# Attention of a four-block transformer on one core: PSUM split as three single and two double banks, weighing in one piece

## The chip, the cores and the metric

The kernel runs on one core of a Trainium2 chip. The metric is the device time of one launch in microseconds (us); the median of the runs is the time of a kernel.

## What is computed

The input x is [2, 1024, 288] in fp32. Four blocks follow one another: a transformer block with attention and MLP, a rotation in a 64-dimensional subspace, a transformer block with a mixture of experts, and a third transformer block. Their attention is the same in form:

```python
q, k, v = (qkv[0], qkv[1], qkv[2])
attn = jax.nn.softmax(jnp.einsum('bhqd,bhkd->bhqk', q, k) * HD ** (-0.5), axis=-1)
o = jnp.einsum('bhqk,bhkd->bhqd', attn, v)
```

There are 16 heads of 18 dimensions and 1024 positions. With three layers and two batch entries, the attention phase runs six times.

## The kernel before

The program is a list of blocks, each with an instruction stream for every engine, ordered by semaphores. `build` runs, for each layer and batch entry, `qkv_phase`, `attention_phase` and `project_phase`, then the MLP. Only `attention_phase` (L1084 to L1300) matters here.

It works on pairs of heads (PAIRS = 8); the two heads of a pair lie in partitions 0 to 63 and 64 to 127. A softmax needs the maximum of each row of scores. So scores are made twice. The **row pass** (`rows`, L1119) makes them with queries on partitions, 128 queries by 1024 keys for both heads, in two halves of 512 keys; DVE takes the maxima (L1222, one reduce for each half, both heads at once). After 8 tiles DVE joins the halves (`nm`, L1228), POOL splits the maxima into two parts (L1240, L1242), PE turns them (`turn_maxima`, L1129, matmul at L1134), ACT copies them out (`mpT`, L1210) and SP's DMAs put them beside the queries (L1262). The **column pass** (`score`, L1137) makes scores again with keys on partitions, the maxima subtracted in the product; ACT takes the exponential into `pr` (L1203), and the **weighing** (`weigh`, L1148) multiplies it with the values into `o_ps`, where eight key tiles accumulate. ACT copies `o_ps` out (L1196), and DMAs, DVE's reciprocal (L1214) and POOL's product (L1247) divide by the sums.

The order on PE is written out by hand in slots (L1166 to L1184). In slot s the row pass works on tile s, the column pass on tile s - 11 (BEHIND), the weighing on tile s - 13 (WEIGH_LAG = 2). There are 64 tiles and 77 slots. The order within a slot is: two scores, row scores of half 0, first half of the weighing, a score, row scores of half 1, a score, second half of the weighing, and, once in eight slots, the turning of the maxima. ACT takes the four exponentials of a slot in order, DVE the two reduces.

PSUM has eight banks of 512 fp32 columns for each partition. Here `row_ps` is two double banks, one for each half of the keys; `col_ps` is three single banks in rotation, which also serve the turned maxima; `o_ps` is one. The waits that matter:

```python
pe.wait_ge(rowmax.sem, rowmax.at(2 * (n - 1) + half + 1))   # L1122: reduce of tile n-1, same half
pe.wait_ge(col_free.sem, col_free.at(n - 2))                # L1143: exponential of entry n-3
pe.wait_ge(col_free.sem, col_free.at(entry(c, 3) + 1))      # L1153: weighing, exponentials of its tile
```

An engine takes its instructions in order, so what stands behind a waiting one waits too. A weighing matmul has fp32 operands and shows as two records for each of its four column groups.

Of the kernel before, what the change touches and what calls it, by code (L numbers as in the profile page):

```python
# [5 lines left out]
F32 = mybir.dt.float32  # L6
# [62 lines left out]
def build(nc, x_in, out, w):  # L69
    top = ExitStack()  # L70
    with top:
# [1012 lines left out]
        def attention_phase(l, b, mem, val, oT):  # L1084

            with ExitStack() as ctx:
# [7 lines left out]
                nm = sb(f"nm{l}{b}", [P, 2, TB], ctx=ctx)  # L1094
                mp = sb(f"mp{l}{b}", [P, 2, 2, TB], F32R, ctx=ctx)
                mpT = sb(f"mpT{l}{b}", [4 * TB, P], F32R, ctx=ctx)
                row_ps = [bank(f"row_ps{l}{b}{i}", ctx, (P, 2, 512)) for i in range(2)]
                col_ps = [bank(f"cps{l}{b}{i}", ctx) for i in range(3)]
                o_ps = bank(f"o_ps{l}{b}", ctx)
                PAIRS = H // 2  # L1100
                ROWS = TB * PAIRS
# [2 lines left out]
                WEIGH_LAG = 2  # L1104
                SLOTS = ROWS + BEHIND + WEIGH_LAG

                def entry(c, e):

                    return 4 * c + e + min(PAIRS, (c + LAG + TB - 1) // TB)

                def turn_entry(p):

                    return p + max(0, 4 * (TB * p - LAG + 1))

                def turned_pair(s):

                    return s // TB - 1 if s % TB == 0 and 0 < s // TB <= PAIRS else None

                def rows(pe, n, half, first):  # L1119
                    p, t = n // TB, n % TB  # L1120
                    if n > 0:
                        pe.wait_ge(rowmax.sem, rowmax.at(2 * (n - 1) + half + 1))  # L1122
                    for h in (first, 1 - first):
                        r = 64 * h
                        mm = pe.matmul(row_ps[half][:, h, :], qs[r:r + KD, p, t * P:t * P + P],  # L1125
                                       ks[r:r + KD, p, half * 512:half * 512 + 512], start=True, stop=True)
                    mm.then_inc(rowscores.sem, 1)

                def turn_maxima(pe, p):  # L1129
                    n = turn_entry(p)  # L1130
                    pe.wait_ge(max_step.sem, max_step.at(2 * p + 2))
                    if n > 2:
                        pe.wait_ge(col_free.sem, col_free.at(n - 2))
                    pe.transpose(col_ps[n % 3][0:4 * TB, 0:P], mp[:, :, :, :].rearrange("p h i t -> p (h i t)").bitcast(F32),  # L1134
                                 ident[:, :]).then_inc(col_filled.sem, 1)

                def score(pe, c, e):  # L1137
                    p, kt, qh, h = c // TB, c % TB, e // 2, e % 2
                    n, r = entry(c, e), 64 * h
                    if kt == 0 and e == 0:  # L1140
                        pe.wait_ge(max_rows_in.sem, max_rows_in.at(32 * (p + 1)))
                    if n > 2:
                        pe.wait_ge(col_free.sem, col_free.at(n - 2))  # L1143
                    pe.matmul(col_ps[n % 3][:, :], ks[r:r + KA, p, kt * P:kt * P + P],  # L1144
                              qs[r:r + KA, p, qh * 512:qh * 512 + 512], start=True, stop=True
                              ).then_inc(col_filled.sem, 1)

                def weigh(pe, c, part):  # L1148
                    p, kt = c // TB, c % TB
                    if kt == 0 and part == 0:  # L1150
                        return
                    if part == 0 or kt == 0:
                        pe.wait_ge(col_free.sem, col_free.at(entry(c, 3) + 1))  # L1153
                    if kt == 0 and p > 0:
                        pe.wait_ge(o_copied.sem, o_copied.at(p))
                    cols = slice(0, 512) if kt == 0 else slice(256 * part, 256 * part + 256)
                    for j in range(4):
                        mm = pe.matmul(o_ps[32 * j:32 * j + 32, cols], val[:, kt, 2 * p + j % 2, :], pr[:, c % 3, j, cols],  # L1158
                                       start=kt == 0, stop=part == 1 and kt == TB - 1)
                    if part == 1:  # L1160
                        mm.then_inc(weighed.sem, 1)

                with nc.Block() as block:
                    @block.tensor
                    def _(pe):
                        for s in range(SLOTS):  # L1166
                            c, v = s - BEHIND, s - BEHIND - WEIGH_LAG
                            if 0 <= c < ROWS:
                                score(pe, c, 0)
                                score(pe, c, 1)  # L1170
                            if s < ROWS:
                                rows(pe, s, 0, 0)
                            if 0 <= v < ROWS:
                                weigh(pe, v, 0)
                            if 0 <= c < ROWS:
                                score(pe, c, 2)
                            if s < ROWS:
                                rows(pe, s, 1, 1)
                            if 0 <= c < ROWS:
                                score(pe, c, 3)  # L1180
                            if 0 <= v < ROWS:
                                weigh(pe, v, 1)
                            if turned_pair(s) is not None:
                                turn_maxima(pe, turned_pair(s))  # L1184

                    @block.scalar
                    def _(act):
                        act.preload_act_table(ACT.Exp)
                        for s in range(SLOTS + 1):
                            c, v = s - BEHIND, s - BEHIND - WEIGH_LAG - 1  # L1190
                            if v >= 0 and v % TB == TB - 1:
                                p = v // TB
                                act.wait_ge(weighed.sem, weighed.at(TB * (p + 1)))
                                if p > 1:
                                    act.wait_ge(normalised.sem, normalised.at(p - 1))
                                act.activation(o_sb[:, p % 2, :], o_ps[:, :], ACT.Copy).then_inc(o_copied.sem, 1)  # L1196
                            if 0 <= c < ROWS:
                                if c > 2:
                                    act.wait_ge(weighed.sem, weighed.at(c - 2))
                                for e in range(4):  # L1200
                                    n = entry(c, e)
                                    act.wait_ge(col_filled.sem, col_filled.at(n + 1))
                                    act.activation(pr[:, c % 3, e, :], col_ps[n % 3][:, :], ACT.Exp).then_inc(col_free.sem, 1)  # L1203
                            p = turned_pair(s)
                            if p is not None:
                                n = turn_entry(p)
# [3 lines left out]
                                act.activation(mpT[:, :], col_ps[n % 3][0:4 * TB, 0:P], ACT.Copy).then_inc(col_free.sem, 1)  # L1210

                    def invert(dve, p):
                        dve.wait_ge(sums_in.sem, sums_in.at(64 * (p + 1)))
# [2 lines left out]
                    @block.vector  # L1216
                    def _(dve):
                        for s in range(ROWS):
                            p, t = s // TB, s % TB
                            for half in range(2):  # L1220
                                dve.wait_ge(rowscores.sem, rowscores.at(2 * s + half + 1))
                                dve.tensor_reduce(mx[:, p % 2, :, t, half], row_ps[half][:, :, :], AX_X, ALU.max  # L1222
                                                  ).then_inc(rowmax.sem, 1)
                            if t == TB - 1:
                                dve.wait_ge(rowmax.sem, rowmax.at(2 * s + 2))
# [32 lines left out]
                    def _(sp):  # L1258
# [29 lines left out]
                rowscores.passed(2 * ROWS)  # L1288
                rowmax.passed(2 * ROWS)
                max_step.passed(2 * PAIRS)  # L1290
                max_found.passed(PAIRS)
                col_filled.passed((4 * TB + 1) * PAIRS)
                col_free.passed((4 * TB + 1) * PAIRS)
# [520 lines left out]
```

## Time and profile before

| | us |
|---|---|
| median of 3 runs | 3065.37 (3064.13 to 3066.14) |
| the profiled execution | 3063.61 |
| its span | 3061.8 |
| PE busy | 2536.5 (83%) |
| DVE busy | 1975.6 (65%) |
| ACT busy | 1301.2 (42%) |

The span is the time from the first to the last instruction; the sum is made against the profiled execution's own time, 1.8 us under the median. Busy shares are means over phases with different limits.

### The profile page before, as it was taken

What the parts mean: (1) busy time and instruction counts of PE and PEld (TensorE: products, weight loads), DVE (VectorE), ACT (ScalarE), POOL (GpSimd) and SP (SyncE); (2) the same over time, 40 slices, a digit from 0 to 9 for tenths busy, and PEclk for the clock granted to TensorE, in tenths of its full rate; (3) what the DMA queues carried; (4) which work ended last, traced back from release to release, by engine and by line L of the source; (5) the groups of instructions that cost most, each with busy time, mean ns of one, the idle gap of its engine ahead of it and who ended that gap; (6) DMA issues with size and microseconds to landing.
All of it is one profiled execution on the core that took longest, in us unless ns stands there. A gap on an engine that the chain in (4) does not pass through costs nothing. (4 is left out here: it accounts for less than half of the span.)

```text
span 3061.8 us, 49753 instructions
## 1 busy us (share of the span) xinstructions
PE 2536.5 (83%) x18390; PEld 1690.0 (55%) x18390; DVE 1975.6 (65%) x3852; ACT 1301.2 (42%) x2643; POOL 152.0 (5%) x298
## 2 busy tenths in 40 slices
PE   6467579978985987997898588989896897799678
PEld 3346353354334965335433388989895333533378
DVE  1467569747948546983794565454657993799364
ACT  1000038834873113783487311111114584478421
POOL 0000000010000000001000000000001001100000
PEclk9965589987996998998799699999998798889789
DMA  4100000000001000000000110010000000000100
GB/s 146 46 1 0 3 7 9 17 8 1 13 20 39 0 17 9 9 14 11 1 13 20 39 39 19 20 40 0 1 14 12 5 13 16 1 6 17 50 1 31
DMA packets 49385, 55.97 MB, mean 18 GB/s; under 512 B 24170, under 2 KB 38716, under 8 KB 48913
## 3 DMA queue, kind: packets, MB, share of 16 engines
q1 hardware_dynamic: 49202, 53.51, 6.2%
q8 instruction: 119, 1.95, 0.3%
q14 instruction: 64, 0.52, 0.1%
HBM read 49.50 MB, written 2.75 MB: 17 GB/s over the span
## 5 line engine op out<-in xcount | busy, mean ns | idle before, releaser
L1222 DVE TENSOR_REDUCE mx<-row_ps 128x2 f32<-128x1024 f32 x768 | 918.6, 1221 | 78.7 <-PE row_ps L1125 74.6
L1203 ACT ACTIVATE pr<-cps 128x512 f32<-128x512 f32 x1536 | 826.0, 600 | 162.3 <-PE cps L1144 139.2
L1125 PE MATMUL row_ps<-ks,qs 54*128 54x512 f32 x1536 | 472.0, 497 | 50.5 <-DVE mx L1222 44.9
L1144 PE MATMUL cps<-qs,ks 56*128 56x512 f32 x1536 | 505.5, 489 | 6.5 <-ACT pr L1203 2.9
L1158 PE MATMUL o_ps<-pr,val 128*32 128x256 f32 (+1 forms) x5760 | 484.4, 411 | 0.0
L1144 PEld LDWEIGHTS cps<-qs,ks 56*128 56x128 f32 x1536 | 211.9, 191 | 338.8 <-ACT pr L1203 271.5
L1460 ACT ACTIVATE g<-up 128x512 f32<-128x512 f32 (+1 forms) x240 | 133.3, 555 | 557.5 <-PE up L789 550.1
L787 PE MATMUL up<-hh,w1h 128*128 (+1 forms) x864 | 250.5, 290 | 66.3 <-DVE w L716 66.3
L1125 PEld LDWEIGHTS row_ps<-ks,qs 54*128 54x128 f32 x1536 | 193.6, 207 | 126.8 <-DVE mx L1222 118.3
L1483 PE MATMUL dn<-w2h,gh 128*128 128x288 f32 x864 | 255.4, 296 | 0.0
L1484 PE MATMUL dn<-w2l,gh 128*128 128x288 f32 x864 | 255.0, 295 | 0.0
L1485 PE MATMUL dn<-w2h,gl 128*128 128x288 f32 x864 | 254.2, 294 | 0.0
L1158 PEld LDWEIGHTS o_ps<-pr,val 128*32 128x32 f32 x5760 | 116.3, 108 | 244.7 <-issue 152.2
L787 PE MATMUL up<-hl,w1h 128*128 (+1 forms) x864 | 249.6, 289 | 0.0
L787 PE MATMUL up<-hh,w1l 128*128 (+1 forms) x864 | 249.4, 289 | 0.0
L787 PEld LDWEIGHTS up<-hh,w1h 128*128 128x128 f32 x864 | 171.0, 198 | 67.9 <-DVE w L716 67.9
L1492 DVE SCALAR_TENSOR_TENSOR ym<-dn,cw,gate_b 128x288 f32<-128x288 f32 x96 | 49.7, 518 | 221.3 <-PE dn L1486 221.3
L787 PEld LDWEIGHTS up<-hl,w1h 128*128 128x128 f32 x864 | 171.1, 198 | 0.0
L787 PEld LDWEIGHTS up<-hh,w1l 128*128 128x128 f32 x864 | 170.7, 198 | 0.0
L1485 PEld LDWEIGHTS dn<-w2h,gl 128*128 128x128 f32 x864 | 162.7, 188 | 0.0
L1484 PEld LDWEIGHTS dn<-w2l,gh 128*128 128x128 f32 x864 | 162.4, 188 | 0.0
L1483 PEld LDWEIGHTS dn<-w2h,gh 128*128 128x128 f32 x864 | 162.1, 188 | 0.0
(254 smaller groups left out, 3287.2 us busy)
## 6 DMA issues: line engine op xcount, KB each, us to landing
inv_b<-inv_d SPq DMA_DIRECT2D x192, 64.0 KB, 2.0
w2r<-in_fc_w SPq DMA_DIRECT2D x6, 1296.0 KB
w1r<-in_fc_w SPq DMA_DIRECT2D x12, 576.0 KB
wa<-in_ada_w SPq DMA_DIRECT2D x6, 864.0 KB
wv<-in_rot_W SPq DMA_DIRECT2D x3, 1536.0 KB
sums<-o_sb SPq DMA_DIRECT2D x192, 2.0 KB, 1.7
wqr<-in_qkv_w SPq DMA_DIRECT2D x6, 432.0 KB
w1r<-in_fc_w SPq DMA_DIRECT2D x18, 144.0 KB
```

The lines of the kernel that those rows point to most:

```text
L787: pe.matmul(out_ap, a(s), b(s), start=n == 0, stop=False)
L1125: mm = pe.matmul(row_ps[half][:, h, :], qs[r:r + KD, p, t * P:t * P + P], ks[r:r + KD, p, half * 512:half * 512 + 512], start=True, stop=True)
L1144: pe.matmul(col_ps[n % 3][:, :], ks[r:r + KA, p, kt * P:kt * P + P], qs[r:r + KA, p, qh * 512:qh * 512 + 512], start=True, stop=True).then ...
L1158: mm = pe.matmul(o_ps[32 * j:32 * j + 32, cols], val[:, kt, 2 * p + j % 2, :], pr[:, c % 3, j, cols], start=kt == 0, stop=part == 1 and kt ...
L1203: act.activation(pr[:, c % 3, e, :], col_ps[n % 3][:, :], ACT.Exp).then_inc(col_free.sem, 1)
L1222: dve.tensor_reduce(mx[:, p % 2, :, t, half], row_ps[half][:, :, :], AX_X, ALU.max).then_inc(rowmax.sem, 1)
L1460: act.activation(g[:, q % 2, 0:size[q], :].rearrange("p i c -> p (i c)"), up_ps[q][:, 0:size[q] * CH], ACT.Gelu_apprx_tanh).then_inc(gelu_ ...
L1483: pe.matmul(o, gh[:, k, f, tok], w2h[:, f, :], start=f == 0, stop=False)
L1484: pe.matmul(o, gh[:, k, f, tok], w2l[:, f, :], start=False, stop=False)
L1485: pe.matmul(o, gl[:, k, f, tok], w2h[:, f, :], start=False, stop=False)
L1492: dve.scalar_tensor_tensor(y[:, i, :], dn_ps[i][:, 0:C], cw[:, n, ex:ex + 1], gate_b[:, l, 1, b, :], ALU.mult, ALU.mult).then_inc(gated.se ...
```

## The change

`row_ps` becomes three single banks in rotation, `col_ps` two double banks. The row matmuls of a slot are four pieces m = 4n to 4n + 3, each with its own wait, on the reduce of piece m - 3, and its own signal; DVE takes four reduces of 512 elements in place of two of 1024. The column pass fills a double bank with both heads before it signals, and ACT takes two exponentials of 1024 elements in place of four of 512. The weighing is one piece of 512 columns at the slot's end. The order in a slot is: scores of both heads for query half 0, row pieces 0 and 1, scores for query half 1, row pieces 2 and 3, weighing, and the turning where there is one.

```diff
-                row_ps = [bank(f"row_ps{l}{b}{i}", ctx, (P, 2, 512)) for i in range(2)]
-                col_ps = [bank(f"cps{l}{b}{i}", ctx) for i in range(3)]
+                row_ps = [bank(f"row_ps{l}{b}{i}", ctx) for i in range(3)]
+                col_ps = [bank(f"cps{l}{b}{i}", ctx, (P, 2, 512)) for i in range(2)]
...
-                def rows(pe, n, half, first):
+                def rows(pe, n, half):
                     p, t = n // TB, n % TB
-                    if n > 0:
-                        pe.wait_ge(rowmax.sem, rowmax.at(2 * (n - 1) + half + 1))
-                    for h in (first, 1 - first):
-                        r = 64 * h
-                        mm = pe.matmul(row_ps[half][:, h, :], qs[r:r + KD, p, t * P:t * P + P],
-                                       ks[r:r + KD, p, half * 512:half * 512 + 512], start=True, stop=True)
-                    mm.then_inc(rowscores.sem, 1)
+                    for h in range(2):
+                        r, m = 64 * h, 4 * n + 2 * half + h
+                        if m > 2:
+                            pe.wait_ge(rowmax.sem, rowmax.at(m - 2))
+                        pe.matmul(row_ps[m % 3][:, :], qs[r:r + KD, p, t * P:t * P + P],
+                                  ks[r:r + KD, p, half * 512:half * 512 + 512], start=True, stop=True
+                                  ).then_inc(rowscores.sem, 1)
...
+                def scores(pe, c, qh):
+                    p, kt, n = c // TB, c % TB, entry(c, qh)
...
+                    if n > 1:
+                        pe.wait_ge(col_free.sem, col_free.at(n - 1))
+                    for h in range(2):
+                        r = 64 * h
+                        mm = pe.matmul(col_ps[n % 2][:, h, :], ks[r:r + KA, p, kt * P:kt * P + P],
+                                       qs[r:r + KA, p, qh * 512:qh * 512 + 512], start=True, stop=True)
+                    mm.then_inc(col_filled.sem, 1)
+
+                def weigh(pe, c):
                     p, kt = c // TB, c % TB
...
+                    pe.wait_ge(col_free.sem, col_free.at(entry(c, 1) + 1))
                     if kt == 0 and p > 0:
                         pe.wait_ge(o_copied.sem, o_copied.at(p))
...
+                        mm = pe.matmul(o_ps[32 * j:32 * j + 32, :], val[:, kt, 2 * p + j % 2, :], pr[:, c % 3, j, :],
+                                       start=kt == 0, stop=kt == TB - 1)
+                    mm.then_inc(weighed.sem, 1)
...
                             if 0 <= c < ROWS:
-                                score(pe, c, 0)
-                                score(pe, c, 1)
+                                scores(pe, c, 0)
                             if s < ROWS:
-                                rows(pe, s, 0, 0)
+                                rows(pe, s, 0)
+                            if 0 <= c < ROWS:
+                                scores(pe, c, 1)
+                            if s < ROWS:
+                                rows(pe, s, 1)
                             if 0 <= v < ROWS:
-                                weigh(pe, v, 0)
...
+                                weigh(pe, v)
...
-                                for e in range(4):
-                                    n = entry(c, e)
+                                for qh in range(2):
+                                    n = entry(c, qh)
                                     act.wait_ge(col_filled.sem, col_filled.at(n + 1))
-                                    act.activation(pr[:, c % 3, e, :], col_ps[n % 3][:, :], ACT.Exp).then_inc(col_free.sem, 1)
+                                    act.activation(pr[:, c % 3, 2 * qh:2 * qh + 2, :], col_ps[n % 2][:, :, :], ACT.Exp
+                                                   ).then_inc(col_free.sem, 1)
...
-                            for half in range(2):
-                                dve.wait_ge(rowscores.sem, rowscores.at(2 * s + half + 1))
-                                dve.tensor_reduce(mx[:, p % 2, :, t, half], row_ps[half][:, :, :], AX_X, ALU.max
+                            for e in range(4):
+                                m = 4 * s + e
+                                dve.wait_ge(rowscores.sem, rowscores.at(m + 1))
+                                dve.tensor_reduce(mx[:, p % 2, e % 2, t, e // 2:e // 2 + 1], row_ps[m % 3][:, :], AX_X, ALU.max
                                                   ).then_inc(rowmax.sem, 1)
```

The turned maxima use the double banks in the same rotation, and the counts of the semaphores follow.

## Rows read from the trace of the kernel before

**Rows 1.** The page: span, busy time, and two groups of part 5.
```profile
span 3061.8 us, 49753 instructions
...
PE 2536.5 (83%) x18390; PEld 1690.0 (55%) x18390; DVE 1975.6 (65%) x3852; ACT 1301.2 (42%) x2643; POOL 152.0 (5%) x298
...
L1222 DVE TENSOR_REDUCE mx<-row_ps 128x2 f32<-128x1024 f32 x768 | 918.6, 1221 | 78.7 <-PE row_ps L1125 74.6
L1203 ACT ACTIVATE pr<-cps 128x512 f32<-128x512 f32 x1536 | 826.0, 600 | 162.3 <-PE cps L1144 139.2
```

**Rows 2.** Busy time by stretch: middle, head and tail of the first attention phase.
```profile
core 0: us, PE busy (x) PEld busy (x) DVE busy (x) ACT busy (x) POOL busy (x), PEclk, DMA share, GB/s
504.91:525.53 20.62, 20.52 (x187) 7.67 (x185) 19.54 (x19) 17.86 (x35) 1.70 (x3) 1.00 0.05 15
436.30:463.00 26.70, 18.89 (x54) 7.29 (x55) 26.10 (x24) 3.22 (x5) 0.42 (x2) 0.56 0.01 1
599.30:625.90 26.60, 26.09 (x243) 10.38 (x235) 0.71 (x4) 23.43 (x46) 2.98 (x4) 1.00 0.09 23
```

**Rows 3.** Timeline of POOL, maxima of two successive pairs: start us, us, engine.
```profile
496.51 0.20 POOL L1240 CAST mp<-nm 128x16 fp32r<-128x16 f32 x1 [20.10 <-DVE nm L1228]
...
517.13 0.20 POOL L1240 CAST mp<-nm 128x16 fp32r<-128x16 f32 x1 [4.05 <-DVE nm L1228]
```

**Rows 4.** Timeline of a half slot in the middle: reduces, scores, row scores, weighing.
```profile
541.62 4.95 DVE L1222 TENSOR_REDUCE mx<-row_ps 128x2 f32<-128x1024 f32 x4
...
544.56 0.50 PE L1144 MATMUL cps<-qs,ks 56*128 56x512 f32 x2
...
544.90 0.40 PE L1125 MATMUL row_ps<-ks,qs 54*128 54x512 f32 x2
...
545.23 0.64 PE L1158 MATMUL o_ps<-pr,val 128*32 128x256 f32 x8
...
545.80 0.50 PE L1144 MATMUL cps<-qs,ks 56*128 56x512 f32 x1
```

**Rows 5.** Timeline of the head: reduces, and row scores that wait for them.
```profile
436.86 4.62 DVE L1222 TENSOR_REDUCE mx<-row_ps 128x2 f32<-128x1024 f32 x4 [4.27 <-PE row_ps L1125]
...
438.14 0.50 PE L1125 MATMUL row_ps<-ks,qs 54*128 54x512 f32 x2 [1.09 <-DVE mx L1222]
...
439.27 0.62 PE L1125 MATMUL row_ps<-ks,qs 54*128 54x512 f32 x2 [0.63 <-DVE mx L1222]
...
440.41 0.80 PE L1125 MATMUL row_ps<-ks,qs 54*128 54x512 f32 x2 [0.51 <-DVE mx L1222]
```

**Rows 6.** Durations of the reduces: of 1024 elements, of 32.
```profile
L1222 DVE TENSOR_REDUCE mx<-row_ps x768: 1171/1226/1228, 436.9 to 2826.9; 128x2 f32<-128x1024 f32 x192
...
L1228 DVE TENSOR_REDUCE nm<-mx x48: 185/186/189, 455.1 to 2828.2; 128x16 f32<-128x32 f32 x48
```

**Rows 7.** Timeline of PE where weighing is in one piece today.
```profile
509.70 0.50 PE L1144 MATMUL cps<-qs,ks 56*128 56x512 f32 x1
...
510.13 1.06 PE L1158 MATMUL o_ps<-pr,val 128*32 128x512 f32 x8
...
511.13 0.50 PE L1144 MATMUL cps<-qs,ks 56*128 56x512 f32 x2
```

**Rows 8.** Timeline around a transpose of the maxima (L1134).
```profile
497.94 0.28 PE L1134 MATMUL cps<-ident,mp 128*32 128x128 f32 x1
...
498.15 0.72 PE L1144 MATMUL cps<-qs,ks 56*128 56x512 f32 x2
...
498.50 0.62 PE L1125 MATMUL row_ps<-ks,qs 54*128 54x512 f32 x2
...
499.15 1.23 DVE L1222 TENSOR_REDUCE mx<-row_ps 128x2 f32<-128x1024 f32 x1 [0.44 <-PE row_ps L1125]
```

**Rows 9.** Two stretches by window, columns as in rows 2.
```profile
2330.00:2340.00 10.00, 6.94 (x47) 5.98 (x47) 7.77 (x20) 7.13 (x18) 1.32 (x2) 1.00 0.00 0
440.00:450.00 10.00, 6.90 (x18) 2.59 (x18) 10.00 (x10) 0.00 (x0) 0.00 (x0) 0.50 0.01 2
```

More of the change, by code:

```diff
@@ L1131, in turn_maxima @@
                     pe.wait_ge(max_step.sem, max_step.at(2 * p + 2))
-                    if n > 2:
-                        pe.wait_ge(col_free.sem, col_free.at(n - 2))
-                    pe.transpose(col_ps[n % 3][0:4 * TB, 0:P], mp[:, :, :, :].rearrange("p h i t -> p (h i t)").bitcast(F32),
+                    if n > 1:
+                        pe.wait_ge(col_free.sem, col_free.at(n - 1))
+                    pe.transpose(col_ps[n % 2][0:4 * TB, 0, 0:P], mp[:, :, :, :].rearrange("p h i t -> p (h i t)").bitcast(F32),
@@ L1135, in turn_maxima @@
                                  ident[:, :]).then_inc(col_filled.sem, 1)
[L1137 to L1140, printed above, removed]
+                def scores(pe, c, qh):
+                    p, kt, n = c // TB, c % TB, entry(c, qh)
+                    if kt == 0 and qh == 0:
                         pe.wait_ge(max_rows_in.sem, max_rows_in.at(32 * (p + 1)))
[L1142 to L1146, printed above, removed]
@@ L1148, in weigh @@
-                def weigh(pe, c, part):
+                    if n > 1:
+                        pe.wait_ge(col_free.sem, col_free.at(n - 1))
+                    for h in range(2):
[4 more added lines that the diff above has]
+                def weigh(pe, c):
@@ L1149, in weigh @@
                     p, kt = c // TB, c % TB
[L1150 to L1153, printed above, removed]
+                    pe.wait_ge(col_free.sem, col_free.at(entry(c, 1) + 1))
                     if kt == 0 and p > 0:
                         pe.wait_ge(o_copied.sem, o_copied.at(p))
-                    cols = slice(0, 512) if kt == 0 else slice(256 * part, 256 * part + 256)
@@ L1157, in weigh @@
                     for j in range(4):
[L1158 to L1161, printed above, removed]
+                        mm = pe.matmul(o_ps[32 * j:32 * j + 32, :], val[:, kt, 2 * p + j % 2, :], pr[:, c % 3, j, :],
+                                       start=kt == 0, stop=kt == TB - 1)
@@ L1168, in _ @@
                             if 0 <= c < ROWS:
-                                score(pe, c, 0)
-                                score(pe, c, 1)
+                                scores(pe, c, 0)
                             if s < ROWS:
-                                rows(pe, s, 0, 0)
-                            if 0 <= v < ROWS:
-                                weigh(pe, v, 0)
[L1175 to L1182, printed above, removed]
+                                rows(pe, s, 0)
[3 more added lines that the diff above has]
+                                rows(pe, s, 1)
+                            if 0 <= v < ROWS:
+                                weigh(pe, v)
                             if turned_pair(s) is not None:
@@ L1209, in _ @@
                                     act.wait_ge(max_rows_in.sem, max_rows_in.at(32 * p))
-                                act.activation(mpT[:, :], col_ps[n % 3][0:4 * TB, 0:P], ACT.Copy).then_inc(col_free.sem, 1)
+                                act.activation(mpT[:, :], col_ps[n % 2][0:4 * TB, 0, 0:P], ACT.Copy).then_inc(col_free.sem, 1)
                     def invert(dve, p):
@@ L1287, in _ @@
                             spread(p)
-                rowscores.passed(2 * ROWS)
-                rowmax.passed(2 * ROWS)
+                rowscores.passed(4 * ROWS)
+                rowmax.passed(4 * ROWS)
                 max_step.passed(2 * PAIRS)
                 max_found.passed(PAIRS)
-                col_filled.passed((4 * TB + 1) * PAIRS)
-                col_free.passed((4 * TB + 1) * PAIRS)
+                col_filled.passed((2 * TB + 1) * PAIRS)
+                col_free.passed((2 * TB + 1) * PAIRS)
                 weighed.passed(ROWS)
```

8 lines of the change are left out of this document (4 added, 4 removed).

## Prediction

> **What bounds the kernel now.** I read the page first, then the stretches by window, then single slots of attention in the timeline. The execution spans 3061.8 us with PE busy for 83% of it, and its two costliest groups are the row pass's maxima on DVE (768 reduces) and the exponentials on ACT (1536) [rows 1]. Both belong to the attention phase, which runs six times. One such phase lasts 189.6 us from its first row matmul (436.3) to its last weighing (625.9), and has three parts: a head in which only the row pass runs, a middle in which each slot holds column scores, row scores and weighing, and a tail of column scores and weighing alone [rows 2]. Of the 64 row slots, 0 to 12 are the head (column scores join in 11 and 12) and 13 to 63, 51 slots, the middle; 13 more make the tail.
>
> In the middle, two marks one pair of heads (8 slots) apart stand 20.62 us apart [rows 3], so a slot takes 2.58 us; in those 20.62 us PE is busy 20.52, DVE 19.54, ACT 17.86, and the clock is 1.00, the upper of its levels [rows 2]. The timeline of a half slot shows why: scores start at 544.56, row scores at 544.90, weighing at 545.23, the next scores at 545.80, that is 1.24 us per half and 2.48 per undisturbed slot, with no gap in PE [rows 4]. Four reduces take 4.95 there, 1.24 apart, so DVE merely keeps PE's pace. When its data are ready it is faster: in the head, each freed bank pair lets PE start its next row scores, at 438.14, 439.27 and 440.41, so reduces are 1.13 apart although one lasts 1.226 [rows 5, 6]; consecutive ones overlap a little. So **PE's order of work bounds the middle, DVE the head.** The other phases are not touched, and pay nothing.
>
> **The change, part by part.** *Reduces.* 4 of 512 elements replace 2 of 1024. A reduce of 32 elements lasts 0.186 us, one of 1024 1.226 [rows 6]: 1.048 ns per element, so one of 512 lasts 0.186 + 480 x 0.00105 = 0.69. Back to back, the spacing of 1.13 less 512 elements gives 0.595, and four of them 2.38 us a slot, against 2.26 now.
>
> *PE's work.* From ends of matmuls [rows 4]: weighing to scores 545.87 to 546.30, about 0.43; scores to row scores 545.06 to 545.30, 0.24. The weighing in one piece exists already, once per pair: the score before it ends at 510.20, the eight records of weighing at 511.19, which is 0.99, and the next scores at 511.63, 0.44 [rows 7]. A slot's bare work becomes 0.99 + 0.44 + 3 x 0.24 = 2.15 instead of 2.48; 0.33 is saved, since PE changes to and from weighing once and not twice.
>
> *The new waits.* This is where it is decided. The row matmuls of a slot are pieces 0 to 3, in three banks, so piece 3 takes the bank of piece 0 of the same slot, and waits until that reduce is over. Today each half has its own bank pair, freed by the reduce of the slot before, long done. Behind piece 3, in PE's order, stand the whole weighing, then the next slot's scores, then its piece 0. Going round once:
> - piece 0's reduce: 0.69
> - its end to the waiting row matmul's start: 0.05 (a reduce of 1.23 from 436.86, then 438.14) [rows 5, 6]
> - that matmul, weights not loaded ahead: 0.50 [rows 5]
> - weighing in one piece: 0.99 [rows 7]
> - scores: 0.44 [rows 7]
> - the next piece 0: 0.24 [rows 4]
> - to its reduce: 0.03 (ends 499.12, reduce at 499.15) [rows 8]
>
> Sum 2.94 us a slot, more than PE's work (2.15) and DVE's (2.38); PE stands still for about 0.8 in each. Once in eight slots the transpose of the maxima stands in the same chain; between weighing and scores it adds 0.22 (497.94 to 498.15, its start to the scores' start) [rows 8], or 0.03 a slot: 2.97.
>
> *Exponentials.* 2 of 1024 replace 4 of 512. Today 826.0 us for 1536 are 0.54 each [rows 1], 2.15 a slot; merged they cost at most that. The two double banks are refilled once an exponential is done, and in 2.97 us two of at most 1.08 leave room: cost nothing in the middle, under the chain's cover. The gating of the weighing on exponentials of two slots before stays off the path too. SP's and POOL's work per pair is unchanged, and three slots of lag at 2.97 give its transfers more time than now.
>
> *Sum of a phase.* Head: 13 x (2.38 - 2.26) = +1.6. Middle: 51 x (2.97 - 2.58) = +19.9. Tail: ACT at up to 2.16 a slot instead of 26.6 / 12 = 2.2, PE 1.67; I take -1.5 of bounds 0 and -4 (both engines at their sum of savings, 0.33 a slot over 13). Together +20.0 us, and six phases +120. The profiled execution took 3063.6, the median is 3065.4, so 1.8 more: **3185 us**.
>
> Unknown prices, with both ends. The load and matmul of piece 3: 0.50 by the waiting row, no less than 0.24 if weights could be loaded ahead, which the wait on the weight load itself excludes; I keep 0.50. Weighing to scores: 0.44 in every row I read, 0.24 if it were like the change from scores to rows; that end is -0.2 x 51 x 6 = -61 us. The upper end is the next paragraph's.
>
> A step where page and row differ: reduces with ready data start 1.13 apart and last 1.226 [rows 5, 6], and I go by this. The Trainium skill ("VectorE: DVE Perf Modes", The DRAIN you can't avoid) says that the next operation does not start until the pipeline is empty; by that, four reduces would take 4 x 0.70 = 2.80. The trace speaks against it.
>
> **The rivals.**
> 1. *Reduces of 512 don't overlap*: spacing 0.70, 2.80 a slot. That is still under 2.94, so only the head pays, 13 x 0.42 x 6 = +33: 3218. For it: in the middle they don't overlap today; but there the data come late. 8%.
> 2. *The clock falls.* PE waits 0.8 of 2.94 us. In the head, at PE busy 6.90 of 10, it is at 0.50, the lower level (1.2 GHz); yet another stretch with 6.94 of 10 has 1.00 [rows 9]. At the lower level a waiting row matmul takes 0.80 instead of 0.50 [rows 5], 1.6 times as long; PE's 2.17 of the chain times 1.6 is 3.5, the chain 4.2. Were a third of the middle so, 17 x 1.25 x 6 = +128: about 3313. 7%. The Trainium skill ("TensorE: Matmul & The Clock Gate", The HAM clock gate) says that activity releases the throttle, which speaks for a PE that speeds up again soon after it is slow and full.
> 3. *The other side: piece 3 does not bind*, as three rotating banks suggest. Then the slower of PE's work and DVE's sets the slot, 2.38 + 0.03, and the middle gains 51 x 0.17 = 8.7, less 1.6 in the head, plus 1.5 in the tail: -8.6 x 6 = -52, 3014. It decides from a chain of 2.58 down, so the seven terms would have to be 0.36 shorter together; the two that are not array work sum to 0.08. Against it stands that each term has a row. The Trainium skill ("Perfetto Trace Analysis", Optimizing Tensor Performance) says that groups should rotate through banks and that larger matmuls are more efficient; the second half is my 0.33. 6%.
> 4. *It does not do what it says*: the wait on piece 0's reduce is met before PE arrives, and PE's savings go to waits elsewhere, so slots stay at 2.58: 3065. 2%.
>
> **How the numbers follow.** The forecast has 77%. Its range goes from -61 (3124) to rival 1 plus some 3 us per phase for the slots after the head, which run at the lower clock until PE is full (3235); I give 3130 to 3235. Rivals 2, 3 and 4 lie outside it with 15%, and about 5% of the rest. Faster by over 0.2% (what a measurement of this kernel can tell): rival 3, 0.06. Within 0.2%: 0.02. Slower: 0.92.
>
> **What would show it.** In the profile after: row slots of 2.94 in the middle, pairs 23.8 apart instead of 20.62; weight loads of row_ps waiting for DVE about 0.6 to 0.8 us once in each slot; weighing as eight records of 1.06 together; reduces of about 0.69, 1536 of them; PE's busy share in the middle near three quarters at clock 1.00; the head near 2.38 a slot. Wrong: pairs under 20.6 apart, or waits of PE that end with ACT and not DVE, or granted clocks under 1.00 in the middle.

## The result, and the profile after

The changed kernel takes 3182.38 us, the median of four runs (3179.64 to 3197.4), against 3065.76 for the kernel before in the same comparison. The ratio is 1.0385, with a 95% interval of 1.0358 to 1.0413. The profiled executions took 3182.68 and 3063.61 us, a difference of 119.1. Executions of one kernel also differ ahead of attention, where in some traces below many of the 48 matmuls of L602 last 1.06 us and not 0.59 and attention starts up to 21 us later, so the time inside the six attention phases is given beside the medians.

The page of the changed kernel; the reduces and exponentials of before are in [rows 1]:

```profile
span 3180.9 us, 44377 instructions
...
PE 2599.8 (82%) x15702; PEld 1725.8 (54%) x15702; DVE 2010.8 (63%) x4620; ACT 1225.0 (39%) x1875; POOL 151.3 (5%) x298
...
L1215 DVE TENSOR_REDUCE mx<-row_ps 128x1 f32<-128x512 f32 x1536 | 947.9, 683 | 175.9 <-PE row_ps L1125 175.1
L1194 ACT ACTIVATE pr<-cps 128x1024 f32<-128x1024 f32 x768 | 743.6, 1022 | 297.1 <-PE cps L1145 296.9
L1125 PE MATMUL row_ps<-ks,qs 54*128 54x512 f32 x1536 | 588.1, 502 | 100.1 <-DVE mx L1215 92.9
L1125 PEld LDWEIGHTS row_ps<-ks,qs 54*128 54x128 f32 x1536 | 261.0, 208 | 343.5 <-DVE mx L1215 317.6
...
L1145 PEld LDWEIGHTS cps<-qs,ks 56*128 56x128 f32 x1536 | 156.8, 193 | 327.7 <-ACT pr L1194 257.0
```

Two groups of weight loads (PEld) on the page of the kernel before:

```profile
L1144 PEld LDWEIGHTS cps<-qs,ks 56*128 56x128 f32 x1536 | 211.9, 191 | 338.8 <-ACT pr L1203 271.5
...
L1125 PEld LDWEIGHTS row_ps<-ks,qs 54*128 54x128 f32 x1536 | 193.6, 207 | 126.8 <-DVE mx L1222 118.3
```

DVE has 1536 reduces of 0.683 us. They are busy for 948 us where it was 919 [rows 1], 29 us more in all, so the reduces' own work can't be where 119 us went. The weight loads of `row_ps` have 343.5 us of idle time ahead of them, 317.6 of it ended by a reduce, where the kernel before has 118.3. The waits of the weight loads of `cps` that end with ACT are as long as before (257.0 and 271.5). They lie beside the weighing: at 543.16 in the timeline below the load has been idle for 0.84 us, while PE's matmuls have no gap there.

The first attention phase by window (middle, head, tail; the columns are the window and its length, then PE, PEld, DVE, ACT and POOL busy, the granted clock, DMA share and GB/s), and below it two successive marks of POOL, one pair of heads apart, as in [rows 2, 3]:

```profile
500.60:524.32 23.72, 21.24 (x130) 8.18 (x129) 20.24 (x35) 16.28 (x19) 1.69 (x3) 1.00 0.04 13
435.90:468.00 32.10, 30.88 (x66) 15.34 (x67) 31.12 (x53) 5.78 (x7) 0.42 (x2) 0.55 0.00 1
620.20:644.60 24.40, 22.14 (x149) 6.27 (x149) 0.95 (x4) 21.43 (x24) 2.97 (x4) 1.00 0.11 25
```

```profile
525.94 0.20 POOL L1233 CAST mp<-nm 128x16 fp32r<-128x16 f32 x1 [5.71 <-DVE nm L1221]
...
549.64 0.20 POOL L1233 CAST mp<-nm 128x16 fp32r<-128x16 f32 x1 [5.77 <-DVE nm L1221]
```

A pair takes 23.70 us and not 20.62, so 2.96 a slot against 2.58. The tail, from the last reduce to the last weighing, takes 24.4 instead of 26.6. The whole phase lasts 208.7 (436.2 to 644.9) instead of 189.6. Over the six phases the trace has 1258.7 against 1142.5, so 116 of the 119 us are inside attention: the heads cost 10 us more, the middles 122 more, and the tails 16 less.

The timeline of the middle shows the chain. Columns are start, duration, engine, and in brackets the idle time and what ended it:

```profile
540.99 2.48 DVE L1215 TENSOR_REDUCE mx<-row_ps 128x1 f32<-128x512 f32 x4 [0.45 <-PE row_ps L1125]
541.03 0.40 PE L1125 MATMUL row_ps<-ks,qs 54*128 54x512 f32 x1
541.74 0.18 PEld L1125 LDWEIGHTS row_ps<-ks,qs 54*128 54x128 f32 x1 [0.75 <-DVE mx L1215]
541.74 0.50 PE L1125 MATMUL row_ps<-ks,qs 54*128 54x512 f32 x1 [0.31 <-DVE mx L1215]
...
542.17 1.06 PE L1155 MATMUL o_ps<-pr,val 128*32 128x512 f32 x8
...
543.16 0.19 PEld L1145 LDWEIGHTS cps<-qs,ks 56*128 56x128 f32 x2 [0.84 <-ACT pr L1194]
543.16 0.50 PE L1145 MATMUL cps<-qs,ks 56*128 56x512 f32 x2
...
543.50 0.40 PE L1125 MATMUL row_ps<-ks,qs 54*128 54x512 f32 x2
...
543.94 2.48 DVE L1215 TENSOR_REDUCE mx<-row_ps 128x1 f32<-128x512 f32 x4 [0.46 <-PE row_ps L1125]
...
544.68 0.18 PEld L1125 LDWEIGHTS row_ps<-ks,qs 54*128 54x128 f32 x1 [0.75 <-DVE mx L1215]
```

The four reduces of a slot start at 540.99. The row matmul of piece 2 ends at 541.43 and PE has nothing it may do: the load for piece 3 starts at 541.74, 0.06 after the reduce of piece 0 (540.99 + 0.69) is over. Then weighing from 542.17, scores at 543.16, the next piece 0 and 1 at 543.50 to 543.90, and the next slot's reduces at 543.94, 2.95 after the last. In both slots shown DVE idles for 0.45 or 0.46, PE's weight loads for 0.75 and its matmuls for 0.31, the last two until a reduce ends.

### The profile page after: what moved, and what is told of

The parts are those of the page before. It is cut to its first block and busy times, and to the rows that moved or that the text cites. A ratio compares the mean times of both kernels' runs of the same rounds, so it can differ in the third digit from the quotient of the medians.

```text
span 3180.9 us, 44377 instructions
## 1 busy us (share of the span) xinstructions
PE 2599.8 (82%) x15702; PEld 1725.8 (54%) x15702; DVE 2010.8 (63%) x4620; ACT 1225.0 (39%) x1875; POOL 151.3 (5%) x298
## 5 line engine op out<-in xcount | busy, mean ns | idle before, releaser
L1215 DVE TENSOR_REDUCE mx<-row_ps 128x1 f32<-128x512 f32 x1536 | 947.9, 683 | 175.9 <-PE row_ps L1125 175.1
L1194 ACT ACTIVATE pr<-cps 128x1024 f32<-128x1024 f32 x768 | 743.6, 1022 | 297.1 <-PE cps L1145 296.9
L1125 PE MATMUL row_ps<-ks,qs 54*128 54x512 f32 x1536 | 588.1, 502 | 100.1 <-DVE mx L1215 92.9
L1125 PEld LDWEIGHTS row_ps<-ks,qs 54*128 54x128 f32 x1536 | 261.0, 208 | 343.5 <-DVE mx L1215 317.6
L1155 PE MATMUL o_ps<-pr,val 128*32 128x512 f32 x3072 | 415.3, 616 | 0.5
L1145 PE MATMUL cps<-qs,ks 56*128 56x512 f32 x1536 | 378.1, 471 | 11.9 <-ACT pr L1194 11.9
L1145 PEld LDWEIGHTS cps<-qs,ks 56*128 56x128 f32 x1536 | 156.8, 193 | 327.7 <-ACT pr L1194 257.0
L1313 PE MATMUL pp<-wp,oT 64*128 64x288 f32 x768 | 109.3, 448 | 66.4 <-PEq L1159 66.4
```

Source lines behind the costliest of these rows:

```text
L1125: pe.matmul(row_ps[m % 3][:, :], qs[r:r + KD, p, t * P:t * P + P], ks[r:r + KD, p, half * 512:half * 512 + 512], start=True, stop=True).th ...
L1145: mm = pe.matmul(col_ps[n % 2][:, h, :], ks[r:r + KA, p, kt * P:kt * P + P], qs[r:r + KA, p, qh * 512:qh * 512 + 512], start=True, stop=True)
L1155: mm = pe.matmul(o_ps[32 * j:32 * j + 32, :], val[:, kt, 2 * p + j % 2, :], pr[:, c % 3, j, :], start=kt == 0, stop=kt == TB - 1)
L1194: act.activation(pr[:, c % 3, 2 * qh:2 * qh + 2, :], col_ps[n % 2][:, :, :], ACT.Exp).then_inc(col_free.sem, 1)
L1215: dve.tensor_reduce(mx[:, p % 2, e % 2, t, e // 2:e // 2 + 1], row_ps[m % 3][:, :], AX_X, ALU.max).then_inc(rowmax.sem, 1)
L1313: mm = pe.matmul(ps[2 * (i % 2) + qh][:, 0:C], oT[r:r + 64, p, i * P:i * P + P], wp[r:r + 64, p, :], start=p == 0, stop=p == H // 2 - 1)
```

## The experiments

Eleven kernels ran. A slot's time is the distance of POOL's marks by eight; an undisturbed slot is one without a transpose of the maxima, read from the reduces. The last column is the time from the first row matmul to the last weighing, over the six attention phases of the profiled execution; the one before it shows when the first of them starts. The median of the kernel before was 3063.99 to 3067.64 beside the experiments.

| kernel | median, us | first phase starts | six phases, us |
|---|---|---|---|
| before | 3065.76 | 436.3 | 1142.5 |
| changed | 3182.38 | 436.2 | 1258.7 |
| changed, piece 3 behind the weighing | 3117.4 | 455.1 | 1177.6 |
| changed, weighing in two halves | 3080.28 | 452.2 | 1149.0 |
| before, one-piece weighing | 3142.82 | 435.4 | 1211.8 |
| the same, scores and rows behind it | 3119.1 | 457.2 | 1181.1 |
| before, four reduces | 3074.02 | 436.5 | 1151.9 |
| before, three row banks | 3086.42 | 436.2 | 1167.2 |
| before, four row banks | 3078.3 | 457.6 | 1152.8 |
| changed, half of each reduce | 3051.35 | 445.3 | 1122.2 |
| changed, half of the weighing | 3185.15 | 436.2 | 1250.4 |
| before, more PE work in the head | 3101.4 | 449.4 | 1176.2 |
| changed, more PE work in the head | 3225.04 | 457.6 | 1299.8 |

A fourth row bank in the changed kernel would be the direct test of the wait, but 4 + 4 + 1 banks are more than the eight of PSUM; so the experiments move the terms of the chain.

**Piece 3 behind the weighing.** In the changed kernel:

```diff
                             if s < ROWS:
-                                rows(pe, s, 1)
+                                rows(pe, s, 1, (0,))
                             if 0 <= v < ROWS:
                                 weigh(pe, v)
+                            if s < ROWS:
+                                rows(pe, s, 1, (1,))
```

> The changed kernel with row piece 3 behind the weighing and not ahead of it. Theory (the chain from piece 0's reduce through piece 3 and the weighing to the next piece 0): the reduce now runs beside the weighing, the chain breaks, a middle slot falls from 2.94 us to some 2.55 undisturbed and 2.7 on average, 3090 to 3115 us. Rival A (four reduces with their fixed parts are the bound): DVE's work is the same, no change, 3175 to 3190. Rival B (the column pass in two double banks makes PE wait for ACT): no change either, 3175 to 3190.

Measured: 3117.4 us (3094.08 to 3119.48), ratio to before 1.0136 (1.0078 to 1.0194). That is 65 us less than the changed kernel, and 81 less inside attention, by an order of PE alone; the banks, reduces and exponentials are the same. The average slot is 2.71, as expected, but an undisturbed one is 2.70 and not 2.55, and the median is 2 us above the expected range. PE's timeline shows which chain took over:

```profile
544.57 0.50 PE L1125 MATMUL row_ps<-ks,qs 54*128 54x512 f32 x1
...
545.85 0.49 PE L1125 MATMUL row_ps<-ks,qs 54*128 54x512 f32 x1
546.27 1.07 PE L1155 MATMUL o_ps<-pr,val 128*32 128x512 f32 x8
547.27 0.49 PE L1125 MATMUL row_ps<-ks,qs 54*128 54x512 f32 x1
```

Piece 3 starts at 544.57 and ends at 545.07. Piece 2 of the next slot takes the same bank, and waits until the reduce of piece 3 is over; it starts at 545.85. Behind it stands the weighing (546.27), and behind that piece 3 again (547.27): 2.70. The sum with the terms of the prediction is 0.03 + 0.69 + 0.05 + 0.50 + 0.99 + 0.44 = 2.70. So the rivals fell, which forecast no change; the theory had named one chain where there are two.

**The weighing in two halves**, in the changed kernel: 256 columns between pieces 1 and 2 and 256 at the end, with the first key tile of eight in one piece at the end, as in the kernel before:

```diff
+                            if 0 <= v < ROWS:
+                                weigh(pe, v, 0)
...
-                                weigh(pe, v)
+                                weigh(pe, v, 1)
```

> The changed kernel with the weighing in two halves again, the first between row pieces 1 and 2. Theory: only half of the weighing stands between piece 3 and the next piece 0, so the chain is 0.43 us shorter, less than PE's work of 2.48, and the slot falls to 2.5 to 2.62, 3065 to 3090 us. Rival A (four reduces): no change, 3175 to 3190. Rival B (double column banks): no change, 3175 to 3190.

Measured: 3080.28 us (3069.2 to 3093.42), ratio 1.0037 (1.001 to 1.0064). That is 102 us less than the changed kernel. POOL's marks:

```profile
535.93 0.20 POOL L1240 CAST mp<-nm 128x16 fp32r<-128x16 f32 x1 [4.45 <-DVE nm L1228]
...
556.87 0.20 POOL L1240 CAST mp<-nm 128x16 fp32r<-128x16 f32 x1 [4.55 <-DVE nm L1228]
```

They are 20.94 apart, 2.62 a slot. The one-piece weighing, in these banks, is nearly the whole loss. The new banks with four reduces and two exponentials cost the rest: 13 us by the medians (3080.28 less the 3067.64 of the kernel before beside it), 6 inside attention, where the heads and middles cost 10 and 16 us more than before and the tails 20 less.

**The one-piece weighing on the banks of before**, nothing else changed:

```diff
-                                weigh(pe, v, 0)
...
-                                weigh(pe, v, 1)
+                                weigh(pe, v)
```

> The kernel before with the weighing in one piece at the slot's end and nothing else changed (two double row banks, three single column banks, two reduces). Theory: the row pass has a bank pair freed a slot before, so the chain of the changed kernel is not there; what is left is that ACT empties its three column banks while PE weighs for 0.99 us, and the scores behind wait for it: slots of about 2.67, 3110 to 3135 us. Rival A (reduces): PE's saved work is a gain, slot at 2.3, under 3020. If the one piece itself were the whole cost in any banks: 3182.

Measured: 3142.82 us (3132.18 to 3166.35), ratio 1.0266 (1.0209 to 1.0322), 8 us above the upper end of what was expected; the tail of a phase, 30.8 us for 26.6, had not been thought of. Inside attention the loss is 69 us, half in the middles and half in the tails; the last phase's tail took 42.4, with the granted clock at 0.64 in it, which is 12 of the 69. The timeline:

```profile
536.50 1.07 PE L1154 MATMUL o_ps<-pr,val 128*32 128x512 f32 x8
...
537.50 0.50 PE L1144 MATMUL cps<-qs,ks 56*128 56x512 f32 x2
...
538.09 1.09 ACT L1196 ACTIVATE pr<-cps 128x512 f32<-128x512 f32 x2 [0.60 <-PE cps L1144]
...
538.74 0.18 PEld L1144 LDWEIGHTS cps<-qs,ks 56*128 56x128 f32 x1 [0.47 <-ACT pr L1196]
538.74 0.50 PE L1144 MATMUL cps<-qs,ks 56*128 56x512 f32 x1
```

Here the same thing happens in the column pass. Four scores share three banks, so the fourth (538.74) waits for the exponential of the first, which starts at 538.09 and lasts 0.60. Behind the fourth stands the weighing. Going round once, from the end of the first scores (537.50 + 0.50 = 538.00): to ACT 0.09, exponential 0.60, to the load 0.05, score 0.50, weighing 0.99, the next first scores 0.44. That is 2.67, the slot seen in the trace. In the kernel before only half a weighing stands behind that score, and its pairs are 20.62 us long, 2.58 a slot.

**The last score and the row scores behind the weighing**, in the kernel of the last run:

```diff
-                            if s < ROWS:
-                                rows(pe, s, 1, 1)
-                            if 0 <= c < ROWS:
-                                score(pe, c, 3)
                             if 0 <= v < ROWS:
                                 weigh(pe, v)
+                            if 0 <= c < ROWS:
+                                score(pe, c, 3)
+                            if s < ROWS:
+                                rows(pe, s, 1, 1)
```

> The run with the weighing in one piece on the banks of before, with the last score and the row scores of the second half moved behind the weighing. Theory for that run's loss (the third and fourth score wait for column banks that ACT has yet to empty, and ACT then idles through the weighing): with one score fewer ahead of the weighing PE waits less, a slot of about 2.63 in place of 2.67 to 2.70, 25 us less than that run, some 3100 to 3120 us. If the piece itself costs the time wherever it stands: no change, 3130 to 3145.

Measured: 3119.1 us (3098.35 to 3119.65), ratio 1.0151 (1.0119 to 1.0183); 24 us less than the run above, as expected, with a pair 21.25 us long (2.66 a slot) for 21.58. Inside attention it is 31 less, of which 12 are the tail at the lower clock. What stands ahead of the long piece matters, not only the piece. It is still slower than the kernel before.

**Four reduces on the banks of before:**

```diff
-                                dve.tensor_reduce(mx[:, p % 2, :, t, half], row_ps[half][:, :, :], AX_X, ALU.max
-                                                  ).then_inc(rowmax.sem, 1)
+                                for h in range(2):
+                                    dve.tensor_reduce(mx[:, p % 2, h, t, half:half + 1], row_ps[half][:, h, :], AX_X, ALU.max
+                                                      ).then_inc(rowmax.sem, 1)
...
```

> The kernel before with four reduces of 512 elements on its two double row banks, and nothing else changed. Theory: four reduces need 2.39 us of DVE and PE 2.48, so the middle stays at 2.58, only the head pays 0.13 us a slot: 3065 to 3080 us. Rival A (the reduces' fixed parts are the cost): most of the 117 us is here, 3150 or more.

Measured: 3074.02 us (3072.87 to 3087.79), ratio 1.0023 (1.0003 to 1.0042). The group on the page and the marks:

```profile
L1223 DVE TENSOR_REDUCE mx<-row_ps 128x1 f32<-128x512 f32 x1536 | 945.1, 682 | 63.9 <-PE row_ps L1125 63.9
```

```profile
519.77 0.20 POOL L1241 CAST mp<-nm 128x16 fp32r<-128x16 f32 x1 [4.00 <-DVE nm L1229]
...
540.40 0.20 POOL L1241 CAST mp<-nm 128x16 fp32r<-128x16 f32 x1 [4.31 <-DVE nm L1229]
```

20.63 apart, as before; 945 us of reduces against 919. What is left, 6 us by the medians (3067.64 for the kernel before beside it) and 9 inside attention, lies in the head, where slots take 2.39 and not 2.26: 13 x 0.13 x 6 = 10, and the profiled executions differ by 10.2 (3073.82 and 3063.61). The rival that blames the reduces is out.

**The row pass of the changed kernel, all else as before**, with three single banks and with four (`row_ps[m % 3]` with a wait on reduce m - 3, or `row_ps[m % 4]` with m - 4; the two heads keep the order of the kernel before):

```diff
-                row_ps = [bank(f"row_ps{l}{b}{i}", ctx, (P, 2, 512)) for i in range(2)]
+                row_ps = [bank(f"row_ps{l}{b}{i}", ctx) for i in range(3)]
...
```

> The kernel before with its row pass as in the changed kernel (three single banks, four reduces, four signals) but column banks and split weighing as before. Theory: the wait of piece 3 on piece 0's reduce is there, but behind it stands only half of the weighing, so it costs little: slot 2.5 undisturbed and 2.62 on average, 3080 to 3105 us. Rival A (reduces, wherever they are) or a rival that puts the cost on three banks alone: 3150 or more.

> As the run with three row banks, with a fourth, so piece 3 waits for a reduce of the slot before. Theory: the wait is gone, the middle is back at PE's 2.48 undisturbed, 3065 to 3080 us, 10 to 25 less than with three. Rival A: the same time as with three banks.

Measured: 3086.42 us (3078.16 to 3108.42), ratio 1.0076 (1.0044 to 1.0108), and 3078.3 (3073.16 to 3098.19), ratio 1.004 (1.0009 to 1.007). The intervals overlap, so the medians alone don't settle the difference of 8 us. The marks of the traces do, those with three banks first, then those with four:

```profile
520.37 0.20 POOL L1241 CAST mp<-nm 128x16 fp32r<-128x16 f32 x1 [4.40 <-DVE nm L1229]
...
541.25 0.20 POOL L1241 CAST mp<-nm 128x16 fp32r<-128x16 f32 x1 [4.50 <-DVE nm L1229]
```

```profile
539.33 0.20 POOL L1241 CAST mp<-nm 128x16 fp32r<-128x16 f32 x1 [4.04 <-DVE nm L1229]
...
559.93 0.20 POOL L1241 CAST mp<-nm 128x16 fp32r<-128x16 f32 x1 [4.22 <-DVE nm L1229]
```

Pairs are 20.88 and 20.60 us long, and inside attention the two differ by 14 us. The wait of piece 3 is there with three banks and costs 0.035 us a slot as long as half a weighing stands behind it.

**Half of each reduce.** In the changed kernel DVE reads 256 of 512 columns, so half of each row's maximum is left out:

```diff
-                                dve.tensor_reduce(mx[:, p % 2, e % 2, t, e // 2:e // 2 + 1], row_ps[m % 3][:, :], AX_X, ALU.max
+                                dve.tensor_reduce(mx[:, p % 2, e % 2, t, e // 2:e // 2 + 1], row_ps[m % 3][:, 0:256], AX_X, ALU.max
```

> The changed kernel with each reduce over 256 of its 512 columns (half of the maxima is left out). Theory: the chain holds one reduce, so a middle slot falls by 0.27 us from 2.94 to 2.67 and the head by four times that: 3025 to 3050 us. Rival A (DVE the bound): four times 0.27 in every slot, a slot down to PE's 2.15 to 2.2, 2900 or less.

Measured: 3051.35 us (3037.19 to 3064.48), 1 us above the expected range. A reduce now takes 0.420, 0.26 less, and the marks:

```profile
540.97 0.20 POOL L1233 CAST mp<-nm 128x16 fp32r<-128x16 f32 x1 [4.55 <-DVE nm L1221]
...
562.59 0.20 POOL L1233 CAST mp<-nm 128x16 fp32r<-128x16 f32 x1 [4.72 <-DVE nm L1221]
```

21.62, that is 2.70 a slot against 2.96, 0.26 less. Four reduces were each shortened by 0.26, and the slot fell by one of them. That is the chain's signature: it holds exactly one reduce. The six heads together fell by 48 us, and not by the 13 x 1.05 x 6 = 82 that four shorter reduces in each slot would give, which is why the time is above the range.

**Half of the weighing**, in seven key tiles of eight (that part of the result is left out):

```diff
-                        mm = pe.matmul(o_ps[32 * j:32 * j + 32, :], val[:, kt, 2 * p + j % 2, :], pr[:, c % 3, j, :],
-                                       start=kt == 0, stop=kt == TB - 1)
+                        mm = pe.matmul(o_ps[32 * j:32 * j + 32, 0:512 if kt == 0 else 256], val[:, kt, 2 * p + j % 2, :],
+                                       pr[:, c % 3, j, 0:512 if kt == 0 else 256],
+                                       start=kt == 0, stop=kt == TB - 1)
```

> The changed kernel with the weighing over 256 of 512 columns in seven key tiles of eight (half of their output is left out). Theory: the chain falls by 0.43 us in seven slots of eight, to 2.51; 3045 to 3075 us. Rival A (DVE the bound, 2.39 and more): no change down to 3175, or as little as a slot of 2.9.

Measured: 3185.15 us (two runs, 3175.64 and 3194.66), more than 100 us above what was expected, with less work. The granted clock of the run is 0.817 where the changed kernel has 0.872. Two stretches by window:

```profile
560.00:600.00 40.00, 36.07 (x254) 16.25 (x248) 38.34 (x66) 31.01 (x35) 3.41 (x6) 1.00 0.06 16
1300.00:1400.00 100.00, 100.00 (x416) 42.80 (x412) 64.99 (x110) 52.93 (x59) 5.08 (x9) 0.50 0.04 10
```

In the first the clock is 1.00 and an undisturbed slot takes 2.51, the 2.94 less 0.43 of the theory. In the second it is 0.50 for the whole 100 us, and such a slot takes 3.73. In three of the six phases the middle ran at the upper level but for its first slot, and they took 191 us each; the others fell to the lower level for a good part and took 220, 237 and 221, together 105 us more. Without these the profiled execution, 3175.64, would lie within the forecast. So the term was right and the forecast of the time wrong: the clock of rival 2 came, in a kernel whose PE has less to do. Two runs show that it was lower, not that the lesser work is why.

**More PE work in the head.** One matmul of 128 fp32 columns after each row half in slots 7 to 12, in the kernel before and in the changed one:

```diff
+                            if 7 <= s < 13:
+                                pe.matmul(o_ps[:, 0:128], ident[:, :], val[:, 0, 0:4, :], start=True, stop=True)
...
```

> The kernel before with one matmul of 128 fp32 columns more in each half slot of slots 7 to 12, into the bank of the weighing, whose first weighing overwrites it. Slots 13 and 14 now take 3.6 to 4.2 and 2.5 to 3.6 us, since they run at the lower clock. If the clock rises with PE's work, it has risen by slot 13: 1.5 to 2.5 us less in each of six phases, 3050 to 3060 us. If PE's own work in the head does not matter or delays the row scores: the same or up to 10 us more.

> The changed kernel with the same extra matmuls in slots 7 to 12. Slot 13 takes 4.58 us there and 2.93 at the upper clock: if the clock has risen by then, 1.6 us or more less in each of six phases, 3165 to 3175 us; if not, 3178 to 3190. Either way a middle slot stays at 2.94, as the chain has it.

Measured: 3101.4 us (3096.83 to 3109.91), ratio 1.0115 (1.0096 to 1.0135), and 3225.04 (3219.63 to 3242.21), ratio 1.0512 (1.0489 to 1.0536). Both lost, by 37 and 43 us (34 and 41 inside attention). The clock had not risen by slot 13: it took 3.7 to 4.0 in the kernel before with these matmuls, and 4.59 in the changed one. In the first of them (attention starts at 449.4, and the clock falls after that):

```profile
445.00:465.00 20.00, 13.11 (x52) 6.03 (x50) 15.73 (x16) 4.55 (x7) 0.63 (x2) 0.67 0.00 1
465.00:480.00 15.00, 15.00 (x44) 7.99 (x44) 12.28 (x12) 1.95 (x4) 0.42 (x2) 0.50 0.00 1
```

PE is busy for all of the second window at 0.50. Slots 7 to 12 took 2.74 to 4.17 there and not 2.26 to 2.52: the extra matmuls stand ahead of the row scores that DVE waits for. In the changed kernel with these matmuls an undisturbed middle slot stayed at 2.94.

## Why the prediction was right, point by point

The forecast of 3185 us and the measured 3182.38 differ by 2.6, and the direction, the mechanism and the middle slot were right. That the difference is so small is in part luck: the middles cost 3 us more than forecast, the tails gave back 7 more, and the stretches outside attention, which should pay nothing, are 3 us longer. By its steps:

- **What bounds.** PE bounds the middle and DVE the head: two more reduces a slot, and 26 us more of them in all, left pairs at 20.63 us and lengthened the head alone (the run with four reduces). Shown.
- **The reduce.** 0.69 was forecast, 0.683 measured; four back to back in 2.48 from 540.99, that is 0.60 apart, which is the 0.595 of the sum. Rival 1 is out: reduces of 512 overlap. Without overlap four would take 4 x 0.683 = 2.73; the trace has 2.48 from the first start to the last end. The prediction quoted half of what the Trainium skill says here: the same section ("VectorE: DVE Perf Modes", The DRAIN you can't avoid) adds that a next operation that is not held starts earlier. The trace agrees with that, and the contradiction that the prediction saw falls away.
- **The chain.** 2.94 forecast, 2.93 to 2.95 measured. The timeline above has its rows, and three experiments each moved a part of it: the order (65 us less), one reduce (0.26 a slot), half a weighing (0.43 a slot, at the upper clock).
- **The transposes.** 0.03 a slot, for a slot average of 2.97; measured 2.96, with 3.15 for the slot that has the transpose.
- **The exponentials.** Forecast to cost nothing in the middle. They are busy for 744 us and not 826, and an undisturbed slot has the chain's own length, so they are off the path.
- **The head.** 2.38 forecast, 2.39 in the trace.
- **The tail.** -1.5 us a phase forecast; the trace has -2.2 in the first and -2.7 on average, a term of the sum that was too small. The sum had divided 26.6 by 12 where it counts 13 slots.
- **What PE's busy share would show.** I wrote near three quarters; it is 21.24 of 23.72, 0.90. This indicator missed. From the end of piece 2 (541.43) to the end of piece 3 (542.24) are 0.81 us, which two row matmuls in sequence do not need (they share one row of 0.40 in [rows 4]). Only 0.31 of them show as idle, since the row of the waiting matmul is itself 0.50 long. The 0.75 ahead of the weight load shows the wait.
- **The clock.** Rival 2 came only for one to four slots where the middle begins; the rest of it is at 1.00. But its price was too small: I had 4.2 us for a slot at the lower level, and the trace has 4.6. Its sum had multiplied PE's terms by 1.6, but the weighing went from 1.06 to 1.93, 1.8 times as long. In the first phase one slot runs so, in which the clock rises:

```profile
469.71 1.93 PE L1155 MATMUL o_ps<-pr,val 128*32 128x512 f32 x8
471.58 0.79 PE L1145 MATMUL cps<-qs,ks 56*128 56x512 f32 x2
...
474.00 1.06 PE L1155 MATMUL o_ps<-pr,val 128*32 128x512 f32 x8
...
476.93 1.07 PE L1155 MATMUL o_ps<-pr,val 128*32 128x512 f32 x8
```

From 469.71 to 474.00 is the slow one, 4.29 between weighings (4.58 between reduces); from 474.00 to 476.93 a slot at the upper level, 2.93. In the second phase the first four slots of the middle took 4.58 to 4.91 by the reduces, and the phase 213.6 us where the first took 208.7. The range's upper end held 3 us per phase for this.
- **The rival on the other side** needed a chain of 2.58 or less. In the trace it is 2.93 to 2.95. With half a weighing in it, it lets a slot take 2.62, and even that is no gain. The fourth rival, slots that stay at 2.58, is out too.

What stays open: what makes the clock fall or rise. Phases with the same instructions stood at different levels in the run with half of the weighing, and PE's busy share does not explain it: PE was busy for 36.07 of 40 us at 1.00 and for 100 of 100 at 0.50. It is also open why the matmuls of L602 last 0.59 us in some executions and 1.06 in others.

No version that does the whole work beat the kernel before. Parts of the change alone cost, each against the median of before beside it and, in brackets, inside attention: four reduces 6 us (9), the row pass in three banks with them 20 us (25), one-piece weighing 75 us (69). These don't add up to the 117 us of the whole (116 inside attention): in the changed kernel the long piece stands in another chain.

## What to carry to other kernels

When j pieces of a step rotate through k banks and k is less than j, the last pieces wait for the consumer of the first pieces of the same step. What stands behind them in the producer's order is then added to that consumer's time. Write that cycle down term by term before merging a long piece of work: PE saved 0.33 us a slot here by weighing once, and lost 0.8 because the weighing stood in the cycle. With the piece split, only the half behind the waiting matmul stands in the cycle, and the slot was 2.62 instead of 2.96.

## What the runs showed of the hardware that was not expected

- The clock can stay at its lower level with PE busy in every record: 100 of 100 us in one window with half of the weighing, 15 of 15 in the head with more matmuls. The Trainium skill ("TensorE: Matmul & The Clock Gate", The HAM clock gate) says that activity releases the throttle; in these windows PE stayed at the lower level with full records, so a full record in the profile is not enough to expect the upper one.
- A smaller load didn't save time: weighing half of the columns in the same kernel gave 3185.15 us against 3182.38, with a granted clock of 0.817 and not 0.872; three of its six phases ran at the lower level for a good part.
- Matmuls can last longer while the granted clock shows 1.00: those of L602, ahead of attention, take 0.59 us in one execution and 1.06 in another, and in both the clock shows 1.00 from 147 to 174 us. The changed kernel first, then the run with four row banks:

```profile
L602 PE MATMUL wide<-wv,s_thirds x48: 591/592/1057, 141.6 to 172.4; 96*2 x48
```

```profile
L602 PE MATMUL wide<-wv,s_thirds x48: 1011/1057/1057, 141.6 to 192.6; 96*2 x48
```

- Changing between fp32 weighing in four column groups and the scores costs PE about 0.2 us more than going from scores to row scores (0.44 against 0.24 from end to end), in every slot read at the upper clock.
